# A recurrent layer and a mixture of experts: the recurrent part rebuilt for four heads at once, with GpSimd adding x in the five mixes

## The edit

The stages are cut anew. Stage A now makes all five mixes and all projections of a 512-token group, in the order w, r, k, v, g; VectorE makes mus times delta, GpSimd adds x. v and silu(g) go to device memory (v_d, g_d) and are loaded back per chunk. ScalarE empties all the projection banks. Stage B handles the four heads in one instruction where it can, prepares a chunk ahead, and does group norm, gate and output projection of earlier chunks in the same loop, instead of in a stage of its own. The stacked z needs two matmul groups instead of five. GpSimd's order becomes: two casts, the 160 adds, the loads for stage B, seven casts.

```diff
+def pool_mix(E, k, m):
+    E.wait_ge(*k.at("tab0"))
+    for g in range(4):
+        for s in MIX:
+            xm = m.xm[MIX_BUF[s]]
...
+            for c in range(NC_):
+                E.wait_ge(*k.at("mb", g, s, c))
+                E.tensor_add(xm[:, c, :], m.musb[c % 2], m.xnT[:, c, g * 512:(g + 1) * 512]).then_inc(
+                    *k.up("p_A", "xmix", g, s, c))
+def v_mix(V, k, m, g, s):
+    slot = MIX_N[s]
+    for c in range(NC_):
+        if g or s != "w" or c >= 2:
+            V.wait_ge(*k.at("xmix", *mix_counts(g, s, c, 2)))
+        V.scalar_tensor_tensor(m.musb[c % 2], m.mus_bank(g, s, c), m.xbias[:, slot * NC_ + c:slot * NC_ + c + 1],
+                               m.dA[:, c, :], ALU.add, ALU.mult)._wait_ge(*k.at("mus", g, s, c)).then_inc(
+            *k.up("v_A", "mb", g, s, c))
-def v_xmix(V, k, m, slot, dbuf, xmix, t0, w, key, sem):
...
-        V.tensor_add(xmix[:, c, 0:w], mb[:, 0:w], m.xnT[:, c, t0:t0 + w])._wait_ge(
-            *k.last(sem)).then_inc(*k.up(sem, "xmix", key, c))
+def pool_B(E, k, m, da):
+    E.wait_ge(*k.at("out", 3, OUT0["g"] + 7))
+    E.dma_start(out=m.w_ot, in_=da["w_ot"].rearrange("(c p) m -> p c m", p=128)).then_inc(
+        *k.dma("d_w_ot", "w_ot"))
...
+def t_state(P, k, m, ci):
+    for h in range(HH):
+        cols = slice(h * VH, (h + 1) * VH)
+        P.matmul(m.ps[2][:, cols], m.khT[j][:, h, :], m.Vc[ci % 3][:, cols], start=True, stop=True).then_inc(
+            *k.up("t_B", "sd", ci, h))
...
+    for h in range(HH):
+        cols = slice(h * VH, (h + 1) * VH)
+        P.matmul(m.ps[1][:, cols], m.q0[j][:, h, :], m.S_bf[:, cols], start=True, stop=False)
+        P.matmul(m.ps[1][:, cols], m.pf[j][:, h, :], m.Vc[ci % 3][:, cols], start=False, stop=True).then_inc(
+            *k.up("t_B", "o_p", ci, h))
+def t_B(P, k, m):
...
+    for ci in range(NCH + 2):
+        if ci < NCH:
+            t_state(P, k, m, ci)
+        if ci + 1 < NCH:
+            t_prepare(P, k, m, ci + 1)
+        if ci >= 2:
+            t_project(P, k, m, ci - 2)
+def v_B(V, k, m):
...
+    for ci in range(NCH + 1):
+        if ci + 3 < NCH:
+            v_exponents(V, k, m, ci + 3)
+        if ci + 1 < NCH:
+            v_prepare(V, k, m, ci + 1)
+        if ci < NCH:
+            v_out(V, k, m, ci)
+            v_state(V, k, m, ci)
+        if ci + 1 < NCH:
+            v_mask(V, k, m, ci + 1)
+        if ci >= 1:
+            v_norm_o(V, k, m, ci - 1)
...
-                pool_cast(E, k, da, wexp, range(0, 1))
+                pool_cast(E, k, da, wexp, range(0, 2))
+                pool_mix(E, k, m)
                 pool_B(E, k, m, da)
-                pool_cast(E, k, da, wexp, range(1, 8))
-                pool_B2(E, k, m, da)
-                pool_cast(E, k, da, wexp, range(8, NE))
+                pool_cast(E, k, da, wexp, range(2, NE))
```

More of the change, by code:

```diff
@@ L182, in __init__ @@
[L182 to L209, removed]
+        self.rT = b(16384, NCH, HH, C)
+        self.kT = b(24576, NCH, HH, C)
+        self.w_x1t = b(32768, NC_, 160)
+        self.w_x2 = [b(34048 + j * D, D) for j in range(2)]
+        self.w_rt = b(36096, NC_, KD)
+        self.w_kt = b(40192, NC_, KD)
+        self.w_vt = b(44288, NC_, VD)
+        self.w_gt = b(52480, NC_, VD)
@@ new lines, in __init__ @@
+        self.a_wt = b(60672, NC_, 64)
+        self.b_wt = b(61184, KD)
+        self.dA = b(61696, NC_, 512)
+        self.xm = [b(65792, NC_, 512), b(69888, NC_, 512), f16(12048, NC_, 512)]
+        self.musb = [b(73984 + j * 512, 512) for j in range(2)]
+        self.t1w = b(75008, 512)
+        self.w_ot = b(32768, NC_, D)
+        self.gnw = b(40960, D)
+        self.gnb = b(41984, D)
+        self.Vc = [b(43008 + j * VD, VD) for j in range(3)]
+        self.Gc = [b(46080 + j * VD, VD) for j in range(3)]
@@ L211, in __init__ @@
+        self.S_bf = b(63488, VD)
+        self.o_bf = [b(64512 + j * VD, VD) for j in range(2)]
+        self.o_n = b(66560, VD)
+        self.og = [b(67584 + j * VD, VD) for j in range(2)]
+        self.ogT = b(69632, NC_, 128)
+        self.ub = b(70656, HH)
+        self.xr = [b(65792 + j * D, D) for j in range(4)]
+        self.wrt = b(69888, NC_, 8)
+        self.tri = b(69952, 256)
+        self.both = b(70208, NT + 1, 8)
         self.ring = [b(16384 + j * 8192, 8192) for j in range(NR)]
@@ L538, in t_rows @@
[L538 to L549, removed]
+MIX = ("w", "r", "k", "v", "g")
+MIX_Z = {"r": (0, 0), "w": (0, 32), "k": (0, 64), "v": (1, 0), "g": (1, 32)}
+MIX_N = {"r": 0, "w": 1, "k": 2, "v": 3, "g": 4}
@@ new lines, in mix_counts @@
+def mix_counts(g, s, c, back):
+    n = (g * 5 + MIX.index(s)) * 8 + c - back
+    return n // 40, MIX[n // 8 % 5], n % 8
+def v_mix(V, k, m, g, s):
+    slot = MIX_N[s]
+    for c in range(NC_):
+        if g or s != "w" or c >= 2:
+            V.wait_ge(*k.at("xmix", *mix_counts(g, s, c, 2)))
+        V.wait_ge(*k.last("v_A"))
+        V.scalar_tensor_tensor(m.musb[c % 2], m.mus_bank(g, s, c), m.xbias[:, slot * NC_ + c:slot * NC_ + c + 1],
+                               m.dA[:, c, :], ALU.add, ALU.mult)._wait_ge(*k.at("mus", g, s, c)).then_inc(
+            *k.up("v_A", "mb", g, s, c))
@@ L692, in v_B, with v_A @@
+def v_A(V, k, m):
+    V.wait_ge(*k.at("mu_x"))
+    V.wait_ge(*k.at("xbias"))
+    V.wait_ge(*k.last("v_r"))
     for i in range(NT - 4, NT):
         V.wait_ge(*k.at("xn_out", i))
[L694 to L702 removed]
@@ L831, in pool_B2 @@
-def pool_B2(E, k, m, da):
-    E.wait_ge(*k.at("sdp", NCH - 1, HH - 1))
-    E.wait_ge(*k.at("Sb", NCH - 1, HH - 1))
-    E.dma_start(out=m.w_gt, in_=da["w_gt"].rearrange("(c p) m -> p c m", p=128)).then_inc(
-        *k.dma("d_w_gt", "w_gt"))
+    V.wait_ge(*k.at("xnT", NT - 1))
+    V.wait_ge(*k.at("gxp", 3))
+    V.wait_ge(*k.at("tab0"))
+    V.memset(m.nb[:, :, 0:1], 0.0).then_inc(*k.up("v_A", "nb0"))
+    for g in range(4):
+        v_delta(V, k, m, g)
+        v_mix(V, k, m, g, "w")
+        v_mix(V, k, m, g, "r")
+        V.wait_ge(*k.at("evac", g, OUT0["e"] + 3))
+        for ci in range(4 * g, 4 * g + 4):
+            for h in range(HH):
+                row = m.nb[:, ci * HH + h, 1:129]
+                V.tensor_tensor_scan(row, m.ones, row, 0.0, ALU.mult, ALU.add)._wait_ge(
+                    *k.last("v_A")).then_inc(*k.up("v_A", "nb", ci, h))
+        v_mix(V, k, m, g, "k")
+        v_mix(V, k, m, g, "v")
+        v_mix(V, k, m, g, "g")
@@ new lines, in v_A, with t_z @@
+    V.tensor_scalar_mul(m.nn, m.nb[:, :, 16:129:32], -1.0)._wait_ge(*k.last("v_A")).then_inc(*k.up("v_A", "nn"))
+    V.tensor_scalar_mul(m.nend, m.nb[:, :, 128], -1.0)._wait_ge(*k.last("v_A")).then_inc(*k.up("v_A", "nend"))
+def t_z(P, k, m, g):
+    P.wait_ge(*k.at("xmu", g, NC_ - 1))
+    if g:
+        P.wait_ge(*k.at("z", g - 1, 1))
+    for j, (n0, n) in enumerate(((0, 96), (96, 64))):
+        for c in range(NC_):
+            last = P.matmul(m.zbank[j][0:n, :], m.w_x1t[:, c, n0:n0 + n], m.xm[0][:, c, :],
+                            start=(c == 0), stop=(c == NC_ - 1))
+        last.then_inc(*k.up("t_A", "zp", g, j))
@@ new lines, in t_mus, with t_out_bank @@
+def t_mus(P, k, m, g, s, c):
+    j, base = MIX_Z[s]
+    if c == 0 and s == "w":
+        P.wait_ge(*k.at("z", g, 1))
+    n = (g * 5 + MIX.index(s)) * 8 + c
+    if n >= 3:
+        before = n - 3
+        P.wait_ge(*k.at("mb", before // 40, MIX[before // 8 % 5], before % 8))
+    P.matmul(m.mus_bank(g, s, c), m.w_x2[j][base:base + 32, c * 128:(c + 1) * 128], m.zt[j][base:base + 32, :],
+             start=True, stop=True).then_inc(*k.up("t_A", "mus", g, s, c))
+def t_out_bank(P, k, m, g, i):
+    n = g * OUTS + i
+    if n >= 3:
+        P.wait_ge(*k.at("evac", (n - 3) // OUTS, (n - 3) % OUTS))
+    return m.out_bank(g, i)
@@ new lines, in t_rows, with t_cols @@
+def t_rows(P, k, m, g, s, i, w, rows):
+    out = t_out_bank(P, k, m, g, OUT0[s] + i)[0:rows, :]
+    for c in range(NC_):
+        if i == 0:
+            P.wait_ge(*k.at("xmix", g, s, c))
+        last = P.matmul(out, w[:, c, i * rows:(i + 1) * rows], m.xm[MIX_BUF[s]][:, c, :], start=(c == 0),
+                        stop=(c == NC_ - 1))
+    last.then_inc(*k.up("t_A", "out", g, OUT0[s] + i))
+def t_cols(P, k, m, g, s, i, w):
+    out = t_out_bank(P, k, m, g, OUT0[s] + i)
+    tt, nh = divmod(i, 2)
+    for c in range(NC_):
+        if i == 0:
+            P.wait_ge(*k.at("xmix", g, s, c))
+        last = P.matmul(out, m.xm[MIX_BUF[s]][:, c, tt * 128:(tt + 1) * 128], w[:, c, nh * 512:(nh + 1) * 512],
+                        start=(c == 0), stop=(c == NC_ - 1))
+    last.then_inc(*k.up("t_A", "out", g, OUT0[s] + i))
@@ new lines, in t_A @@
+def t_A(P, k, m):
+    for name in ("w_x2", "w_x1t", "w_rt", "w_kt", "w_vt", "w_gt", "a_wt", "b_wt"):
+        P.wait_ge(*k.at(name))
+    P.wait_ge(*k.at("xnT", NT - 1))
+    P.wait_ge(*k.at("gatesT", 3))
+    for g in range(5):
+        if g:
+            for i in range(4):
+                t_cols(P, k, m, g - 1, "g", i, m.w_gt)
+        if g < 4:
+            t_z(P, k, m, g)
```

(250 more changed lines are left out.)

498 lines of the change are left out of this document (116 added, 382 removed).

## The computation

```python
xn = layernorm(x)
# recurrent layer: T 2048, D 1024, 4 heads, key 128 and value 256 per head
delta = shifted(xn) - xn
z  = tanh((xn + delta * mu_x) @ W_x1.T)                    # 5 slots of 32
mus = einsum('blnr,dnr->blnd', z, W_x2) + x_bias           # r, w, k, v, g
r = (xn + delta * r_mu) @ W_r.T                            # 512 wide; k the same
w = tanh((xn + delta * w_mu) @ A_w.T) @ B_w.T + b_w
v = (xn + delta * v_mu) @ W_v.T                            # 1024 wide; g the same
w = -exp(w)
def step(S, q, k, v, w):                                   # per head, over the tokens
    kv = k[:, None] * v[None, :]
    o = einsum('k,kv->v', q, S + u[:, None] * kv)
    return exp(w)[:, None] * S + kv, o
o = groupnorm_per_head(o) * gn_weight + gn_bias
s = (o * silu(g)) @ W_o.T
# feed-forward: 8 experts of 4096, the best two per token, and a shared one
ffn = SCALE * (shared(xn) + sum(gates * experts(xn)))
out = x + s * silu(ffn)
```

## Where the time went without the edit

| what | us |
|---|---|
| three timed runs | 4021.76, 4212.89, 4325.73 (median 4212.89) |
| the profiled execution, its own time | 4021.0 |
| its span, slowest of 8 cores | 4019.5 (3971.6 on the fastest) |
| TensorE, VectorE, ScalarE, GpSimd busy in the span | 2549.5, 1277.0, 824.1, 341.3 |
| nine casts, 16384 KB each: median from issue to landing | 476.8 |

### One profiled run, no edit

How to read it: one execution, slowest core, us unless ns; L and a number is a source line. 1 busy time by engine, 2 the same in 40 slices (tenths; PEclk the granted TensorE clock), 3 DMA queues, 4 the chain that set the end, 5 groups by cost and what they waited for, 6 DMA issues and landing times.

```text
span 4019.5 us, 49291 instructions; the slowest of 8 cores (3971.6 to 4019.5 us)
## 1 busy us (share of the span) xinstructions
PE 2549.5 (63%) x17857; PEld 1772.1 (44%) x17857; DVE 1277.0 (32%) x4013; ACT 824.1 (21%) x2142; POOL 341.3 (8%) x380
## 2 busy tenths in 40 slices
PE   2455322222222220055555999999999999999889
PEld 2111111111111010022213888888888888865566
DVE  5455454545454543344452000000000000022233
ACT  2000122222222225500001122222222122222212
POOL 1200000000000000000001111111111111101100
PEclk9676655555555555566666999999999999999999
DMA  6590699999999997900004999999999999966654
GB/s 158 56 112 0 73 110 110 112 112 111 110 111 112 111 110 106 116 27 16 16 21 135 323 334 339 331 325 323 330 321 327 312 304 320 334 213 207 215 185 147
DMA packets 97565, 716.82 MB, mean 178 GB/s; under 512 B 15159, under 2 KB 42631, under 8 KB 65040
## 3 DMA queue, kind: packets, MB, share of 16 engines
q0 software_dynamic: 55136, 643.19, 71.5%
q1 hardware_dynamic: 42192, 70.47, 5.3%
HBM read 829.38 MB, written 196.12 MB: 255 GB/s over the span
## 4 chain that ended last, share of the span: by engine, by line
PE 56%; DVE 23%; DMA 7%; issue 7%; ACT 6%; SPq 1%; DVEq 1%; another core or an unknown queue 1%; POOL 0%; ACTq 0%; POOLq 0%
PE ps L1012 16%; PE ps L1030 16%; PE ps L548 7%; PE ps L1133 5%; DVE arena L531 4%; DMA out<-arena 4%; PE ps L541 3%; DVE arena L534 3%; ACT arena L818 2%; DMA arena<-x 2%; PE ps L1153 2%; DVE arena L515 2%; PE ps L935 1%; PE ps L791 1%; DVE arena L743 1%
## 5 line engine op out<-in xcount | busy, mean ns | idle before, releaser
L1012 PE MATMUL ps<-arena 128*128 128x256 bf16 x5888 | 649.6, 273 | 16.6 <-DMA arena<-wexp,arena 11.8
L1030 PE MATMUL ps<-arena 128*128 128x256 bf16 x5888 | 646.5, 273 | 0.0
L1012 PEld LDWEIGHTS ps<-arena 128*128 128x128 bf16 x5888 | 577.0, 98 | 85.6 <-issue 17.6
L1030 PEld LDWEIGHTS ps<-arena 128*128 128x128 bf16 x5888 | 575.2, 98 | 66.2
L1048 ACT ACTIVATE arena<-ps,arena 128x256 bf16<-128x256 f32 x736 | 306.6, 470 | 991.4 <-PE ps L1012 952.5
L523 PE MATMUL ps<-arena 32*128 32x128 bf16 (+1 forms) x352 | 107.5, 327 | 411.4 <-DVE arena L531 320.0
L548 PE MATMUL ps<-arena 128*128 128x512 bf16 x768 | 276.9, 539 | 53.2 <-DVE arena L534 44.5
L791 PE MATMUL ps<-arena 128*32 128x32 bf16 (+3 forms) x256 | 51.7, 202 | 388.8 <-DVE arena L743 388.8
L1071 DVE COPY arena<-ps 128x256 f32<-128x256 f32 x184 | 78.2, 425 | 582.8 <-PE ps L1030 582.8
L982 POOL DMA_INDIRECT arena<-wexp,arena x184 | 172.4, 937 | 1042.3 <-PE ps L1030 542.2
L523 PEld LDWEIGHTS ps<-arena 32*128 32x128 bf16 x352 | 31.3, 98 | 491.9 <-issue 491.9
(11 more groups left out here) (169 smaller groups left out, 2000.4 us busy)
## 6 DMA issues: line engine op xcount, KB each, us to landing
wexp<-wx POOLq DMA_DIRECT2D x9, 16384.0 KB, 476.8
arena<-wexp POOLq DMA_DIRECT2D x32, 2048.0 KB
y_d<-arena SPq DMA_DIRECT2D x46, 512.0 KB
arena<-x SPq DMA_DIRECT2D x16, 512.0 KB, 6.2
s_scr<-arena SPq DMA_DIRECT2D x16, 512.0 KB, 2.6
arena<-s_scr SPq DMA_DIRECT2D x64, 128.0 KB
arena<-x SPq DMA_DIRECT2D x64, 128.0 KB
out<-arena SPq DMA_DIRECT2D x64, 128.0 KB, 3.7
```

Source lines behind the costliest of these rows:

```text
L1012: mm = P.matmul(m.bank(0, (fb // 2) % 2)[:, (fb % 2) * 256:(fb % 2 + 1) * 256], w[:, fi, c, :], m.xgT[b % 2][:, c, :], start=(c == 0), sto ...
L1030: mm = P.matmul(m.bank(2, t)[:, 0:256], m.H[b % 2][:, f, t * 128:(t + 1) * 128], w[:, f, :], start=(f == 0), stop=(f == 31))
```

## Measured

Run time went down by 3.5%.

The changed kernel took 3884.66 us (median of four runs, 3877.58 to 3903.27); against the kernel before (4021.76 and 4031.78 us) the ratio is 0.9654, with a 95% interval of 0.9592 to 0.9717. It is faster by 3.5%, where 3490 us was forecast. In the profiled execution the experts begin at 2027 us instead of 2165, and what follows is as long as before. So the first part gained some 140 us of the 560 that were forecast. Executions in which the cores of one die were granted a lower clock took longer and enter no ratio here; the 4212.89 and 4325.73 us of the kernel before are such, and so are one of the two runs with all casts last and every run with the early casts moved behind the projections.

A forecast was written before the change was run, and what follows sets the result against it. The prediction took projections, w_ot and seven weight casts to bound the first part: 510 + 30 + about 1065 = 1605 us. With 15 and the experts' 1855 the sum was 3475; it predicted 3490 us, range 3400 to 3690.

The forecast's parts named there:

- the 560 that were forecast: First part, before the experts: they were to start some 560 us earlier than in the kernel before.
- that is not what ends the first part: Recurrence: 15 us of VectorE work per chunk, at most 30 with waits; 18 steps end before 1100 us, ahead of the casts.
- Projections at 510 us: Mixes and projections: 100 us per group of 512 tokens with hand-overs, so the projections end near 510 us.
- Seven casts in 1065 us and w_ot in 30: After the last projection: w_ot takes 30 us, then seven queued weight casts about 1065, before the experts start.
- the 1095: The time for w_ot and the seven casts behind it, forecast as 30 + about 1065 us.
- instead of 15: The 15 us that the sum adds between the end of the casts at 1605 us and the experts' 1855.
- the 1620 of the sum: Start of the experts in the forecast sum: 1605 us to the end of the casts, plus 15.
- GpSimd's add: Mixes in the projections: two to three times VectorE's 0.42 us per add, 35 to 50 us per group.
- the way to the other side: Mixes: 160 GpSimd adds cost 5 us each on the path, casts start near 1050, time about 4030 us.

## Looking back

### Why the prediction was wrong

The direction was right and the size was not: 3490 us was forecast, within 3400 to 3690, and 3884.66 measured.

**The main cause.** The change takes v, gate and the output in pieces of 128 to 256 KB through device memory while the expert weights are being cast by bulk transfers, and each such piece, where all go over one queue, then costs 43 us instead of the 1.7 to 3.7 that it takes without casts. The 16 DMA engines take one packet of each queue in turn; a packet of the casts is 32 KB, one of the small transfers 1 to 2 KB (786 packets of 24.71 MB against 786 of 1.42 MB in the same stretch). A small transfer of 128 rows is 144 packets, so nine per engine, and each waits for a packet of a cast. At the casts' 109 GB/s an engine writes 32 KB in 4.8 us, and nine are 43 us. With the casts alone made of 4 KB packets, same bytes, order and weights, the kernel took 3587 us, a ratio to the kernel before of 0.8911 (0.8875 to 0.8947): 297 of the 395 us that were missing. With 8 KB packets it took 3642. Both lie within the forecast range. With the stores of s alone put on ScalarE's queue a chunk took 88 us instead of 171, and the kernel 3792.57. The Trainium skill's "DMA: Bandwidth & Descriptors", section "Queues, rings and completion order", states that each engine goes round the queues "at packet granularity"; the trace agrees, with 3227, 3224 and 3226 packets of three queues in one stretch when the stores were put on a queue of their own.

**The step that failed: "that is not what ends the first part".** With these words the prediction set the recurrence aside: it priced it at 15 to 30 us per chunk from instructions and hand-overs, had it done before 1100 us, and took the casts as a separate line of work that only had to be finished. The two meet in the DMA engines. It gave the transfers of v, g and s no term at all. Beside the casts a chunk has four transfers on one queue and takes 171 us. The recurrence, forecast to be done before 1100 us, ended at about 2020, some 155 us after the last cast instead of 500 us before it.

**Projections at 510 us: right alone, wrong beside casts.** The prediction took 100 us per group of 512 tokens. In the changed kernel the projections ended at 746 us. With all casts moved behind the recurrent part they ended at 513 us and the recurrence took 360 us more, 20 for each of its 18 steps. So the compute terms held. The 233 us between are the stores of v and g that stood beside the two early casts.

**Seven casts in 1065 us and w_ot in 30: right.** From the issue of w_ot, the output weight, at 746 us to the last landing at 1863 are 1117 us, 22 more than the 1095. The sum of the misses is 236 us in the projections, 22 in the casts and 149 of recurrence behind the last cast (164 instead of 15), together 407 us; the experts start at 2027 instead of the 1620 of the sum. These terms do not add up as causes, though: taking one away does not give its time back. With the early casts moved behind the projections these ended at 510 us, and the experts still started at 2060. The casts fill the DMA engines for about 1400 us in sum, and whatever part of the changed kernel with small transfers on its path stands beside them crawls.

**GpSimd's add: priced right.** The prediction took two to three times VectorE's time for the add and named as the way to the other side that each of 160 adds costs 5 us on the path. That did not come: an add took 1.157 us, 2.7 times VectorE's 0.424 for the same shape. The Trainium skill's "GPSIMD Engine Reference", section "Elementwise — side-by-side cycle accounting", gives a ratio of 1.96 for float32; in bf16 this trace has the larger one, and the measurement decides. The adds were on the path, as the prediction had it: from 491 to 745 us, where no cast ran, they make 22.5% of the chain that ended last, 57 of 254 us, with TensorE 86% busy. At this price the projections still ended at 513 us where no cast stood beside them.

**Why the kernel before was not hit.** It kept v in the core's memory, made the gate in its last stage, and stored s after the last cast had landed (first at 1717 us); the stores landed in 2.6 us each. From 460 to 1525 us, in its recurrence, the DMA engines moved 3680 packets of the casts' queue and none of SyncE's. So the recurrence, slow by itself with 67 us per chunk, had no small transfer that could wait for the casts.

### What to carry to other kernels

A bulk transfer and a stream of small ones on different queues are not independent: price a small transfer beside a bulk one as its packets per engine (here a sixteenth of its rows, and one) times the time of the bulk packet on one engine, not by its bytes and not by its landing time on an idle chip. Read the packets of each queue in one stretch; if the counts are equal and the sizes far apart, the remedy is to make the bulk packets smaller, by runs that can't be joined in memory, or to spread the small transfers over more queues; only moving the bulk transfer in time may just move the wait. And when a change shortens the compute of a stage that runs beside a long background copy, ask what new traffic it brings to the engines of that copy.

### What the runs showed of the hardware

- While each queue had work, the DMA engines served two and three queues packet for packet: 786 to 786, and 3227 to 3224 to 3226.
- A transfer of 128 rows between the core's memory and device memory was 144 packets, nine per engine.
- A transfer of 128 KB and one of 256 KB, both of 128 rows, waited the same 43 us beside the casts.
- Writing a contiguous cast as rows of 512 elements instead of 2048 left its packets at 31.4 KB; only runs with gaps in memory made them smaller (4.0 and 8.1 KB).
- Packets of 4 KB cost the casts nothing when they ran alone: 109 GB/s, as with 32 KB.
- TensorE's granted clock was 0.85 in the projections without casts and 0.51 where a chunk took 171 us and TensorE was busy 13 of them, so near the 1.2 GHz level there. With 4 KB packets it was 0.56 and a chunk took 39.8 us, so the clock did not make the 171.
